# Gathered rows of a mixture-of-experts block: transposes moved from TensorE to DMA

## What was changed

For experts 1 to 7 SyncE issues one transposing DMA for each gathered tile, from `xsb` straight to `xT`. It waits for the tile's gather and for the last up product of the expert ahead, which reads `xT`. TensorE's transposes and VectorE's copies of these experts go; expert 0 keeps them. Piece c now holds features 128 c to 128 c + 127, so the weights are read in that row order as well. The scratch `rs` of the 32-row tile moves from the space of `xsb` to that of the queries `qt`.

```diff
-XAT = ((0,), (1,), (2, 3), (4,), ())
...
-        rs = S["moe"][0:64, 16 * CAP:16 * CAP + 2 * D].bitcast(F32)
+        rs = S["qt"][0:64].rearrange("p a b c -> p (a b c)").bitcast(F32)
...
@@ SyncE
+            def transpose_rows(e):
+                q.wait_ge(m["t_r"], 2 * e)
+                q.wait_ge(m["t_p"], 16 * e)
+                for j in range(5):
+                    r = 128 if j < 4 else 32
+                    q.wait_ge(m["xs%d" % j], 16 * (e + 1))
+                    q.dma_start_transpose(out=S["xT"][:, :, j * 128:j * 128 + r], in_=xsb[0:r, j, :]
+                                          ).then_inc(m["xt"], 16)
+
+            for e in range(E):
+                if e in YB:
+                    read_and_store_y(e, YB[e])
+                if e + 1 < E:
+                    transpose_rows(e + 1)
...
@@ GpSimd
-                                in_=src.rearrange("(p c) f -> p c f", c=8)[:, 4 * ch:4 * ch + 4, :]).then_inc(m["w%d" % i], 16)
+                                in_=src.rearrange("(c p) f -> p c f", c=8)[:, 4 * ch:4 * ch + 4, :]).then_inc(m["w%d" % i], 16)
...
             def gather_x(e, j):
-                if j == 0 and e >= 1:
-                    g.wait_ge(m["t_x"], 5 * e)
+                if j == 0 and e == 1:
+                    g.wait_ge(m["t_x"], 5)
                 if j == 0 and e >= 2:
-                    g.wait_ge(m["v_ea"], 5 * (e - 2) + 2)
+                    g.wait_ge(m["xt"], 80 * (e - 1))
...
@@ TensorE
-                    mm = t.transpose(bankb(2 * k)[:, c * 128:c * 128 + r], xsb[0:r, j, c:D:8], S["eyeb"][0:r, 0:r])
+                    mm = t.transpose(bankb(2 * k)[:, c * 128:c * 128 + r], xsb[0:r, j, c * 128:(c + 1) * 128], S["eyeb"][0:r, 0:r])
...
-                t.wait_ge(m["v_x"], 5 * (e + 1))
+                if e == 0:
+                    t.wait_ge(m["v_x"], 5)
+                else:
+                    t.wait_ge(m["xt"], 80 * e)
...
-                    if e + 1 < E:
-                        for j in XAT[q]:
-                            x_tile(e + 1, j)
-                    elif q == 0:
+                    if e + 1 == E and q == 0:
                         range_flag()
...
@@ VectorE
             def evac_q(u, k):
                 v.wait_ge(m["t_q"], u + 1)
+                if u >= 2:
+                    v.wait_ge(m["v_ea"], 5 * (u - 2) + 2)
...
-                    if e + 1 < E:
-                        for j in XAT[q]:
-                            evac_rows(e + 1, j)
-                    elif q == 0:
+                    if e + 1 == E and q == 0:
                         set_flag()
...
@@ ScalarE
-                if e + 1 < E:
-                    s.wait_ge(m["t_x"], 5 * (e + 1) + 2)
```

More of the change, by code:

```diff
@@ L39 @@
 XSLOTS = 16
-SEM_NAMES = (["qc", "qk", "qwo", "qc2", "xw", "sc", "as"]
+SEM_NAMES = (["qc", "qk", "qwo", "qc2", "xw", "sc", "as", "xt"]
              + ["x%d" % i for i in range(XSLOTS)]
@@ L43 @@
              + ["w%d" % i for i in range(NW)]
-             + ["t_pre", "t_tr", "t_pj", "t_tm", "t_q", "t_s", "t_pv", "t_uz", "t_gt", "t_wp",
+             + ["t_pre", "t_tr", "t_pj", "t_tm", "t_q", "t_s", "t_pv", "t_gt", "t_wp",
                 "t_x", "t_hf", "t_r", "t_hr", "s_rr", "v_rr", "v_hr", "t_g", "t_p", "t_o", "t_wf", "t_y",
@@ L206, in plan @@
                 use(("Q", next_unit(e)), (0, 1, 2))
-            if e + 1 < E:
-                for j in XAT[q]:
-                    use(("X", e + 1, j), [k for k in ((0, 1, 2, 3) if q >= 2 else (0, 1, 2)) if k != where[("O", e, q)]])
     return where, before
@@ L411, in _, with read_and_store_y @@
                 store_y(i)
-            for e, b in YB.items():
+            def read_and_store_y(e, b):
                 q.wait_ge(m["sc"], 80 * e)
```

## What the kernel has to compute

```python
xn = _layernorm(x, axis=-1)
x = x + _L0_attn_ref(xn, ...) + _L0_ffn_ref(xn, ...)

# the feed-forward part
gates = _sinkhorn((xn @ router_w.T + router_b) / temp)
topk_vals, topk_idx = jax.lax.top_k(gates, 2)
topk_gates = topk_vals / (sum(topk_vals) + 1e-08)
g = relu(einsum('btd,edf->btef', xn, wg))
p = einsum('btd,edf->btef', xn, wp)
all_out = einsum('btef,efd->bted', g * p, wo)
out = xn + sum over the two experts of gathered all_out * topk_gates
```

## Where the time went without the edit

| | us |
|---|---|
| median of 3 runs (lowest to highest) | 1004.07 (995.01 to 1005.21) |
| the profiled execution's own time | 993.12 |
| its span on the slowest core | 991.5 (cores: 979.1 to 991.5) |
| TensorE busy | 947.3 (96%) |
| VectorE, ScalarE, GpSimd busy | 362.2, 377.0, 222.4 |

### One profiled run, no edit

The page is one execution under the profiler, slowest core; times in us unless marked ns, Lnnn a source line. Parts: engine busy times, 40 slices in busy tenths (PEclk is TensorE's granted clock), DMA queues, the critical chain, the costliest instruction groups (busy, mean ns, idle before and its releaser), DMA issues.

```text
span 991.5 us, 20449 instructions; the slowest of 8 cores (979.1 to 991.5 us)
## 1 busy us (share of the span) xinstructions
PE 947.3 (96%) x8003; PEld 428.8 (43%) x8003; DVE 362.2 (37%) x556; ACT 377.0 (38%) x461; POOL 222.4 (22%) x249
## 2 busy tenths in 40 slices
PE   5787999999999999999999999999999999999997
PEld 2532344444444443444434444444344444444443
DVE  5844332361117113352416242162414411163432
ACT  3867555105540454215450345305451265301110
POOL 5713212113221311222112302113112312111101
PEclk8888899999999999999999999999999999999999
DMA  9999999999899799989999799898999798798821
GB/s 260 311 166 296 181 167 233 164 185 170 148 203 167 163 166 186 199 195 191 223 206 160 185 215 214 182 204 180 226 177 182 179 175 165 149 207 177 209 85 69
DMA packets 77109, 186.43 MB, mean 188 GB/s; under 512 B 5551, under 2 KB 5807, under 8 KB 76975
## 3 DMA queue, kind: packets, MB, share of 16 engines
q0 software_dynamic: 65056, 146.58, 81.1%
q1 hardware_dynamic: 11952, 38.45, 11.6%
HBM read 250.31 MB, written 38.80 MB: 292 GB/s over the span
## 4 chain that ended last, share of the span: by engine, by line
PE 89%; DVE 3%; ACT 3%; issue 2%; DMA 2%; another core or an unknown queue 1%; SPq 0%; POOLq 0%; DVEq 0%; ACTq 0%
PE psum L926 44%; PE psum L986 22%; PE psum L800 6%; PE psum L753 5%; PE psum L963 3%; PE psum L904 2%; ACT s_Eb L1720 2%; DMA s_ring<-x 2%; PE psum L810 2%; PE psum L1012 1%; PE psum L704 1%; DVE s_bst L1189 1%; PE psum L999 1%; PE psum L767 0%
## 5 line engine op out<-in xcount | busy, mean ns | idle before, releaser
L926 PE MATMUL psum<-s_xT,s_ring 64*128 64x512 bf16 (+1 forms) x3728 | 474.5, 377 | 6.3 <-remote 4.8
L1720 ACT ACTIVATE s_Eb<-psum 128x1024 bf16<-128x1024 f32 x256 | 247.4, 1024 | 206.7 <-PE psum L754 187.5
L926 PEld LDWEIGHTS psum<-s_xT,s_ring 64*128 64x128 bf16 (+1 forms) x3728 | 199.2, 94 | 256.1 <-issue 56.4
L1563 DVE TENSOR_TENSOR s_moe<-s_rl,psum 128x512 bf16<-128x512 bf16 x128 | 88.0, 688 | 398.2 <-PE psum L926 393.9
L986 PE MATMUL psum<-s_ring,s_moe 128*128 128x512 bf16 x992 | 220.4, 379 | 0.4 <-DVE s_yg L1475 0.3
L1752 ACT ACTIVATE s_rl<-psum 128x512 bf16<-128x512 f32 x128 | 76.5, 597 | 237.8 <-PE psum L926 231.6
L986 PEld LDWEIGHTS psum<-s_ring,s_moe 128*128 128x128 bf16 x992 | 95.3, 98 | 111.7 <-issue 1.3
L753 PE MATMUL psum<-s_qt,s_P 64*128 64x512 bf16 x256 | 81.2, 387 | 6.7 <-ACT s_Eb L1720 4.8
L754 PE MATMUL psum<-s_qt,s_kk 64*128 64x512 bf16 x256 | 81.5, 388 | 0.0
L523 POOL DMA_INDIRECT y<-s_yg,s_lsts x32 | 31.6, 988 | 190.0 <-DVE s_yg L1475 184.7
L478 POOL DMA_DIRECT2D s_ring<-wg x32 | 25.4, 801 | 214.5 <-PE psum L963 120.0
(11 more groups left out here) (200 smaller groups left out, 610.2 us busy)
## 6 DMA issues: line engine op xcount, KB each, us to landing
s_ring<-wg POOLq DMA_DIRECT2D x32, 1024.0 KB
s_ring<-wp POOLq DMA_DIRECT2D x32, 1024.0 KB, 29.3
s_ring<-wexp POOLq DMA_DIRECT2D x32, 1024.0 KB, 33.7
s_ring<-x SPq DMA_DIRECT2D x16, 512.0 KB, 16.7
y<-s_ring SPq DMA_DIRECT2D x16, 512.0 KB, 12.2
s_yg<-y SPq DMA_DIRECT2D x16, 512.0 KB, 14.3
y<-s_yg SPq DMA_DIRECT2D x16, 512.0 KB, 8.1
xn_rows<-s_moe SPq DMA_DIRECT2D x16, 256.0 KB, 10.4
```

Of the source, the lines that this page charges most:

```text
L926: return t.matmul(bank(2 * k + i), wt[:, c % 4, (ft % 8) * 128:(ft % 8 + 1) * 128], S["xT"][r0:r1, c, 0:TC], start=start, stop=stop)
L1563: v.tensor_tensor(hT[:, p, 0:TC], S["rl"][:, n % 2, :], bank(2 * k + 1), ALU.mult).then_inc(m["v_h"], 1)
L1720: s.activation(out=S["Eb"][:, n2 % 4, :], in_=slot(WHERE[("S", n2)]), func=AF.Exp, scale=SC).then_inc(m["s_ex"], 1)
```

## Expected

The prediction took TensorE to bound the kernel where the change acts: 1004 us less 20 for the transposes gave 984, plus 2 for an occasional late landing made 986 us, range 970 to 1050.

## Timing with the edit

New time over old: 1.0804, so slower.

| | before | after |
|---|---|---|
| median, us | 1000.9 (4 runs) | 1080.1 (4 runs, 1075.03 to 1092.89) |
| ratio to before | 1 | 1.0804, 95% interval 1.0749 to 1.0858 |
| TensorE matmul busy, slowest core | 947.3 us | 943.8 us |
| TensorE waiting for the transposed rows | - | 109.4 us |

The kernel became 8% slower. The ratio is taken over the executions in the faster of the machine's two states, and the profiled one of after (1092.89 us, the longest of the four) is not among them, so where a size matters another core with a span of 1069.0 us is set beside its slowest one.

The account below looks back on a forecast made before the run.

Parts of the forecast that it names:

- TensorE bounds the stretch: Down products of an expert: TensorE's chain has no gap; removing 2.86 us of transposes at 7 places gives 20.0 us.
- The new order of the weight rows costs nothing: Weight loads: the new row order keeps pieces of 4 KB and should cost the same.
- The five DMAs land in about 20 us: Between experts, SyncE's queue: 1.1 MB lands in 20 us, within some 30 us; 2 us added for occasional late landings.
- A DMA share of 1.08 means late weight loads at worst: Middle of the stage: DMA engines at share 1.08, so weight loads get later, but are issued most of a stage ahead.
- The way to the slow side: Before seven experts: transposing DMAs at half pace or worse land after 38 us, TensorE stands 8 us; 1040 us, slower 0.40.

## Looking back

### Why the prediction was wrong

The prediction gave 986 us with a range of 970 to 1050; measured were 1080.1 us, 8.0% above before. The main cause: between two experts the five transposing DMAs move 544 rows in 4,512 packets, mostly of 256 bytes, while four weight loads that start at the same moment keep the same 16 DMA engines busy, and the engines serve the two queues one packet for one packet (1,018 and 1,013 in 11.8 us). On the slowest core they land after 36 to 37 us in four of the seven places and after 50 to 65 us in the other three, where the down products cover 30.4 us, so TensorE stands for 82.5 us in all (a core with a span of 1069.0 us) to 109.4 us (the slowest core).

- **TensorE bounds the stretch, and taking 2.86 us of transposes from it seven times gives 20 us: right.** With no transposes at all for those experts the kernel took 972.86 us, 21.5 us less than the 994.41 us of the kernel before in the same batch, with the up products of those experts on old rows.
- **The new order of the weight rows costs nothing: right.** Alone it took 996.17 us, ratio 0.9938 (0.9852 to 1.0025).
- **The five DMAs land in about 20 us, inside the some 30 us of the down products, with 2 us in all for an occasional late one: this step failed.** It scaled a plain read of y by its bytes: 512 KB in 14.3 us, so 31 us for 1.1 MB, and less with overlap. But that read moves in long packets (560 for 2.06 MB from 561.4 to 580 us of the kernel before), and a transposing DMA in pieces of 256 bytes. Beside a busy queue it is the number of packets that is paid: while both queues had work, each got every other packet. With the four loads held back until the transposes have landed the same packets landed in 14.8 us in the stage looked at, at the same 32 ns of engine time each, and the kernel took 1012.35 us. Plain copies in 256 byte pieces, with nothing transposed, were as late (36.5 us; 1057.25 us), and in 2 KB pieces the bytes cost nothing that can be seen (973.64 us, the loads running).
- **A DMA share of 1.08 means late weight loads at worst: the wrong reading of that row.** The share was the warning: a new user of full engines is itself late, and here the new user was the one with the deadline.
- **The way to the slow side, a transposing DMA at half the pace of a plain one, 38 us to land and 8 us of standing, 1040 us: the path was right, its reason was not.** Late transposes did make TensorE stand before each of the seven experts, but not because transposing is slow: plain copies in the same pieces were as late, and transposing itself added some 2%. The 38 us were about right for four places (36 to 37 us, some 6 us of standing) and too small for the first two and the last, where TensorE stood for 19 to 35 us. The mean wait was 11.8 us a place on one core and 15.6 on the slowest. The clock was left out. After a wait the granted clock stood at 0.56 for 5 us, near the 1.2 GHz level, and the up products took 492.5 us instead of 474.5, 18 us more.

The Trainium skill, page "DMA: Bandwidth & Descriptors", section "Queues, rings and completion order", says that each DMA engine takes turns between the queues it has work for, packet by packet. The trace agrees: 1,018 packets of the transposes and 1,013 of the weight queue in the same 11.8 us. The same page, section "Latency and other measured facts", gives 261 GB/s for a transposing DMA with a non-contiguous middle dimension; by it 1.11 MB would be, as an estimate, 4.3 us. Here it was 1.11 MB in 14.8 us (75 GB/s) with the weight loads held back and in 36.5 us (30 GB/s) beside them; the measurement decides.

Why the first two places and the last take 50 to 65 us and not 36 is known only in part. In the fourth place 925 transposing packets went in the first 3.4 us, while GpSimd's queue was at a share of 45%, and 1,657 in the last 8.1 us, after the first four of them had landed. In the first place that queue was at 108% and only 132 went in the first 7 us, and from then on one went for each packet of the other queue, nearly to the end (659 and 658 from 225 to 235 us). Why the queue was behind at the start of that place stays open, as does whether the transposes would hide if they could start before the last up product. An earlier start needs a second tile for the transposed rows and was not tried.

### What to carry to other kernels

Before work is moved to DMA, count its packets and not only its bytes, and look for what else is let go by the same event: a small transfer in 256 byte pieces with a deadline, issued together with megabytes of prefetch, gets one packet through for each packet of the prefetch. If the prefetch can wait, hold it back, and then look who shares the engines with it at its new place. A wait that is put on the bounding engine can cost more than its length: here 18 us more on the up products at the lower clock, beside 109 us of waiting.

### What was not expected of the hardware

- Issuing a DMA can hold the engine that issues it: the third and fourth transposes of each place kept SyncE for 11 to 15 us each, in the first and the last place the second too (12.8 and 8.9 us), where the first two otherwise took 1.2 to 2.3 us (of the plain copies in one stage three took 0.6 to 0.7 us and the fourth 13.69).
- Two queues that both have work are served one packet for one packet, however long the packets: 1,018 packets with 0.25 MB in them beside 1,013 with 2.01 MB, in 11.8 us.
- A transposing DMA cost the kernel little more than a plain copy of the same piece size: 1080 against 1057 us, with 32 against 23 ns of engine time a packet.
- The same 1.07 MB of plain copies for each expert, beside the same loads, cost TensorE 69.8 us of standing in 256 byte pieces and none in 2 KB pieces.
